# State-space stages: a quarter of the products with C move from VectorE to GpSimd, and the scan leaves those states in SBUF

## The chip, the cores and the metric

The kernel runs on one core of a Trainium2 chip. The metric is the device time of one execution of the whole program in microseconds (us), as the median of several runs. Engines are named as the profile does: PE is TensorE, DVE is VectorE, ACT is ScalarE, POOL is GpSimd, SP is SyncE, which here issues the DMAs.

## The reference

The program is a stack of four blocks, each with a mixer and a gate, over 8 sequences of 512 steps with 128 channels. Two of the mixers, called L0a and L2a here, are selective state-space layers with 256 inner channels and 16 states per channel. Their core is a recurrence in time:

```
def step(h, inp):
    d_t, B_t, C_t, u_t = inp
    dA = jnp.exp(d_t[:, :, None] * A)
    dBu = (d_t * u_t)[:, :, None] * B_t[:, None, :]
    h = dA * h + dBu
    y = jnp.einsum('bds,bs->bd', h, C_t)
    return (h, y)
...
y = jnp.swapaxes(ys, 0, 1) + u * D
y = y * jax.nn.silu(res)
out = y @ out_proj_w
```

Each of the 16 states of a channel has its own decay `dA` and input `dBu`; `y` sums over the states the product of the state with C.

## The kernel before

The function `mamba_net` makes one such stage and is called twice, for L0a near the start of the program and for L2a in its last quarter. The 256 channels are two halves d = 0 and 1 of 128 partitions; the 512 time steps lie along a row. For every sequence the kernel goes through the 16 states n, and for each (n, d) there are five steps on five places:

- ScalarE: `da = exp(delta * decay)` into PSUM (L2173), four slots, slot (2n + d) mod 4.
- GpSimd: `dbu = du * B` into SBUF (L2100), four slots. B and C of the sequence lie in `bc_all`, spread over all partitions by DMA in four quarters of four states.
- VectorE: the scan over time (L2218), which reads `da` from PSUM and `dbu` from SBUF and writes the states over `da` in PSUM.
- VectorE: the product with C, `hc = da * C` into SBUF (L2225), four slots.
- TensorE: an identity matmul that adds `hc` to `y` in PSUM (L2304).

What sets the order is the code: each engine has a program of its own, in which the states follow each other and the other work of the stage stands at fixed states. `back` is the work of a sequence's states and its end, `front` prepares the next sequence (norm, turn to channels, input projection, convolution taps, silus, projection to dt, B and C, the step size). VectorE does for each state two scans and then two products; GpSimd two products with B. Between the engines stand semaphores that count: GpSimd waits for the scan that frees a slot of `dbu` (two states before), VectorE's product for the matmul that frees a slot of `hc` (two states before), ScalarE's exponential for the product that frees a slot of `da`.

Some VectorE work besides the state loop is named in the prediction. After state 0 of the next sequence comes the end of the one before: `ty` (L2229), then the gate `yz` (L2233), and then the norm of the sequence to come, in L0a the square `sq` of the input (L2199) and in L2a its statistics (L2194). After state 1 follows the copy of the result out of PSUM (L2243). After state 13 comes the step size for the next sequence: `delta` twice (L2206) and `du` twice (L2209), released by ScalarE's logarithm (L2136). GpSimd has a short chain for the norm (L2081 to L2087) after its products of state 2. The DMA that refills a quarter of `bc_all` for the next sequence waits on SyncE's queue for the last product with C of that quarter.

Of the kernel before, what the change touches and what calls it, by code (L numbers as in the profile page):

```python
# [10 lines left out]
ALU = mybir.AluOpType  # L11
# [3 lines left out]
P = 128  # L15
C = 128
BATCH, SEQ = 8, 512
# [1903 lines left out]
def mamba_net(nc, g, name, w, center, residual):  # L1921
# [6 lines left out]
    D2 = inner // P  # L1928
# [4 lines left out]
    QUARTERS, QN = 4, states // 4  # L1933
    NS = list(range(states))
    ND = [(n, d) for n in NS for d in range(D2)]
    FRONT = ([("norm",), ("turn",)] + [("in", c) for c in range(D2)] + [("tap", i) for i in range(2 * D2)] +
             [("silus",), ("dbc",), ("dt",)])

# [7 lines left out]
    with stage(nc, name) as r:  # L1946
# [26 lines left out]
        bc_all = r.sb("bc_all", [P, QUARTERS, 2, QN, SEQ])  # L1973
        dbu = r.sb("dbu", [P, 4, SEQ])
        hc = r.sb("hc", [P, 4, SEQ])
        ty = r.sb("ty", [P, D2, SEQ])
        yz = r.sb("yz", [P, D2, SEQ])
        result = r.sb("result", [P, 2, TT, C])
        ring = r.banks("ring", [r.ps("ring0", [P, 512]), r.ps("ring1", [P, 512])], RING)
        da = r.ps("da", [P, 4, 512])  # L1980
# [9 lines left out]
        passed = r.sem("passed")  # L1990
# [4 lines left out]
        stepped = r.count("stepped", range(D2))  # L1995
        da_ready = r.count("da_ready", ND)
        dbu_ready = r.count("dbu_ready", ND)
        scanned = r.count("scanned", ND)
        hc_ready = r.count("hc_ready", ND)
        added = r.count("added", ND)  # L2000
        yz_ready = r.count("yz_ready", ["y"])
        out_full = r.count("out_full", ["o"])
# [27 lines left out]
        @block.sync  # L2030
        def _(e):
            r.give_credit(e)
            for dst, src in ((w_in, "w_in"), (w_x, "w_x"), (w_dt, "w_dt"), (w_out, "w_out"), (cols, "cols"), (ln, "ln"),
                             (a_log, "a_log")):
                e.dma_start(dst[:], w[src]).then_inc(loaded, 16)

            def store(b, par):
                e.wait_ge(*stored(b, "s"))
                e.dma_start(g.s_dram[bass.ds(b, 1)].rearrange("o (t p) c -> p (o t) c", p=P),
                            result[:, par]).then_inc(sent[par], 16)  # L2040
            def spread_bc(b, par):

                e.wait_ge(*ring.read(b, ("dbc",)))
                e.sem_inc(passed, 1)
                e.dma_start(bc_dram[par].rearrange("a n t -> (a n) t"), dbc[rank:rows, par]).then_inc(rows_out[par], 16)
                e.wait_ge(rows_out[par], (b - par) * 8 + 32)
                e.sem_inc(passed, 1)
                for i in range(QUARTERS):
                    if type(b) is not int or b:
                        e.wait_ge(*hc_ready(b - 1, (QN * i + QN - 1, D2 - 1)))  # L2050
                        e.sem_inc(passed, 1)
                    e.dma_start(bc_all[:, i].rearrange("p a n t -> p a (n t)"),
                                bc_dram[par:par + 1, :, QN * i:QN * i + QN].rearrange("o a n t -> o a (n t)").broadcast_to(
                                    [P, 2, QN * SEQ])).then_inc(bc_in[i], 16)

            for par in range(2):
                e.sem_inc(sent[par], 16)
                e.sem_inc(rows_out[par], 16)
            spread_bc(0, 0)
            spread_bc(1, 1)  # L2060
            with e.Fori(0, BATCH // 2 - 1) as i:
                store(i * 2, 0)
                spread_bc(i * 2 + 2, 0)
                store(i * 2 + 1, 1)
                spread_bc(i * 2 + 3, 1)
            store(BATCH - 2, 0)
            store(BATCH - 1, 1)
            for par in range(2):
                e.wait_ge(sent[par], 16 * (BATCH // 2 + 1))

        @block.gpsimd
        def _(e):
            e.memset(upad[:, :, 0:taps - 1], 0.0)
            e.memset(half[:], -0.5)
            e.memset(eps[:], EPS)
            e.drain().then_inc(zeroed, 1)

            def front(b, par, kind, key=None):
                if kind == "norm":
                    e.wait_ge(*measured(b, "m"))  # L2080
                    e.tensor_tensor(rstd[:], mv[:, :, 1], eps[:], ALU.add)  # L2081
                    e.drain()
                    e.tensor_tensor(rstd[:], rstd[:], half[:], ALU.pow)
                    e.drain()
                    e.tensor_tensor(shifted[:], rstd[:], mv[:, :, 0], ALU.mult)
                    e.drain()
                    e.tensor_scalar(shifted[:], shifted[:], -1.0, None, ALU.mult).then_inc(rstd_ready.sem, 1)  # L2087

            def back(b, par, kind, key=None):
                if kind == "state":  # L2090
                    n = key
                    for d in range(D2):
                        s = (2 * n + d) % 4
                        if d == 0:
                            if n == 0:
                                e.wait_ge(*stepped(b, D2 - 1))
                            if n % QN == 0:
                                e.wait_ge(bc_in[n // QN], b * 16 + 16)
                        e.wait_ge(*scanned(b, (n, d), 4))
                        e.tensor_tensor(dbu[:, s], du[:, par, d], bc_all[:, n // QN, 0, n % QN], ALU.mult).then_inc(dbu_ready.sem, 1)  # L2100

            sequences(e, front, back, after_state(norm=2, turn=3, silus=7, dbc=8, dt=11))

        @block.scalar
        def _(e):
# [59 lines left out]
            def back(b, par, kind, key=None):  # L2165
                if kind != "state":
                    return
                n = key
                if n == 0:
                    e.wait_ge(*stepped(b, D2 - 1))  # L2170
                for d in range(D2):
                    e.wait_ge(*hc_ready(b, (n, d), 4))
                    e.activation(da[:, (2 * n + d) % 4], delta[:, par, d], ACT.Exp,  # L2173
                                 scale=decay[:, d, n:n + 1]).then_inc(da_ready.sem, 1)

# [3 lines left out]
        def _(e):  # L2179
# [31 lines left out]
            def back(b, par, kind, key=None):  # L2211
                if kind == "state":
                    n = key
                    for d in range(D2):
                        i = 2 * n + d
                        e.wait_ge(*da_ready(b, (n, d)))
                        e.wait_ge(*dbu_ready(b, (n, d)))
                        e.tensor_tensor_scan(da[:, i % 4], da[:, i % 4], dbu[:, i % 4], 0.0, ALU.mult, ALU.add).then_inc(scanned.sem, 1)  # L2218
                    for d in range(D2):
                        i = 2 * n + d  # L2220
                        e.wait_ge(*scanned(b, (n, d)))
                        if d == 0 and n % QN == 0:
                            e.wait_ge(bc_in[n // QN], b * 16 + 16)
                        e.wait_ge(*added(b, (n, d), 4))
                        e.tensor_tensor(hc[:, i % 4], da[:, i % 4], bc_all[:, n // QN, 1, n % QN], ALU.mult).then_inc(hc_ready.sem, 1)  # L2225
                elif kind == "gated":
                    e.wait_ge(*added(b, ND[-1]))
                    for d in range(D2):
                        e.scalar_tensor_tensor(ty[:, d], uc[:, par, d], cols[:, d, taps + 2:taps + 3], y_ps[:, d],  # L2229
                                               ALU.mult, ALU.add)  # L2230
                    e.drain()
                    e.wait_ge(*out_full(b, "o", 1))
                    e.tensor_tensor(yz[:], ty[:], zs[:, par], ALU.mult).then_inc(yz_ready.sem, 1)  # L2233
                elif kind == "result":
                    e.wait_ge(*out_full(b, "o"))
                    dst, x = result[:, par], g.f[:, bass.ds(b * TT, TT), :]

                    e.wait_ge(sent[par], (b - par) * 8 + 16)
                    o = y_ps[:, 0].rearrange("p (t c) -> p t c", t=TT)
                    if residual:  # L2240
                        e.tensor_tensor(dst, o, x, ALU.add).then_inc(stored.sem, 1)
                    else:
                        e.tensor_copy(dst, o).then_inc(stored.sem, 1)  # L2243
# [4 lines left out]
        def _(e):  # L2248
# [49 lines left out]

            def back(b, par, kind, key=None):
                def add(n, d):  # L2300
                    e.wait_ge(*hc_ready(b, (n, d)))
                    if (n, d) == (0, 0):
                        e.wait_ge(*stored(b, "s", 1))
                    e.matmul(y_ps[:, d], g.ident[:], hc[:, (2 * n + d) % 4], start=n == 0, stop=n == states - 1).then_inc(added.sem, 1)  # L2304

                if kind == "state":
                    n = key
# [1713 lines left out]
```

## Time and profile before

| what | us |
|---|---|
| median of 3 runs | 8431.38 |
| lowest and highest of them | 8424.31, 8488.79 |
| the profiled execution, own time | 8455.97 |
| its span in the trace | 8454.1 |

Over the span the page gives PE 80% busy, DVE 66%, ACT 59% and POOL 50%. These are averages over stages that have different limits. The state-space stages take two pieces of the span: L0a from its first scan to its last product runs from 76 to 640 us and L2a from 6775 to 7337 us. Everything between and after them is other stages that the change does not touch. A sequence in the middle of L0a takes some 71.5 us from scan to scan of the same state.

In the rows below a time at the start of a line is the start in us from the span's begin, the next number how long the merged instructions took together, "x2" how many there are, and in brackets how long the engine was idle before and what released it.

### The profile page before, as it was taken

To read this page: it belongs to the slowest core of one execution; us is meant where nothing else is said; L and a number is where in the kernel's file an instruction comes from. 1 tells how busy PE (TensorE), PEld (TensorE's weight loads), DVE (VectorE), ACT (ScalarE), POOL (GpSimd) and SP (SyncE) were. 2 spreads that over 40 slices of the span, in tenths; PEclk is the share of its full clock that TensorE was granted. 3 is DMA by queue.
4 is the path that set the end of the run, shared out by engine and by line. 5 is a ranking of instruction groups with operands and counts; after the bars stand their busy time and mean duration, and the time that the engine had idled before them with its cause. 6 is when DMAs were issued, how large, how long until landed. Compare 5 with 4: busy or idle time off the path is not lost. (4 is left out here: it accounts for less than half of the span.)

```text
span 8454.1 us, 243652 instructions
## 1 busy us (share of the span) xinstructions
PE 6789.6 (80%) x92884; PEld 4792.7 (57%) x92884; DVE 5620.9 (66%) x11929; ACT 4975.8 (59%) x10706; POOL 4197.0 (50%) x3732
## 2 busy tenths in 40 slices
PE   5777999999999999999999599987888577633267
PEld 2325666666666666666666488885555323323245
DVE  6895776777677677677677377766667488735332
ACT  4545777777777777777777344436767554302122
POOL 4555665666566566566666245554444355430000
PEclk8888999999999999999999699998999788866578
DMA  3221111111111111111111200000000132321001
GB/s 126 120 98 52 40 41 50 40 38 49 42 41 49 41 38 48 42 41 46 43 41 39 74 5 5 6 13 22 15 23 16 39 146 108 149 68 52 21 0 30
DMA packets 234165, 413.24 MB, mean 49 GB/s; under 512 B 41944, under 2 KB 125360, under 8 KB 214128
## 3 DMA queue, kind: packets, MB, share of 16 engines
q1 hardware_dynamic: 225344, 377.76, 14.2%
q8 instruction: 742, 12.16, 0.6%
q10 hardware_dynamic: 1584, 15.21, 0.4%
q0 software_dynamic: 6144, 5.25, 0.4%
q14 instruction: 351, 2.88, 0.1%
HBM read 208.61 MB, written 32.18 MB: 28 GB/s over the span
## 5 line engine op out<-in xcount | busy, mean ns | idle before, releaser
L763 POOL TENSOR_TENSOR L0f_qr<-L0f_qs,L0f_table 128x512 f32<-128x512 f32 x776 | 989.2, 1275 | 461.9 <-ACT L0f_qs L804 358.9
L1018 PE MATMUL L0f_ring<-L0f_wqkv,L0f_hT 128*128 128x512 f32 x2324 | 1173.3, 611 | 42.2 <-ACT L0f_hT L799 37.5
L770 POOL TENSOR_TENSOR L0f_qr<-L0f_qr,L0f_m 128x512 f32<-128x512 f32 x776 | 984.9, 1269 | 162.2 <-issue 106.5
L834 ACT ACTIVATE L0f_scores<-L0f_scores,L0f_nmx,L0f_rn 128x64 f32<-128x64 f32 x3072 | 982.5, 400 | 132.0 <-DVE L0f_nmx L939 130.8
L1075 PEld LDWEIGHTS L0f_o<-L0f_pT,L0f_vmix 64*64 64x64 f32 x18480 | 759.1, 137 | 158.7 <-issue 136.0
L1075 PE MATMUL L0f_o<-L0f_pT,L0f_vmix 64*64 64x32 f32 x18480 | 801.4, 221 | 50.6 <-ACT L0f_pT L842 31.8
L1075 PE MATMUL L0f_o<-L0f_pT,L0f_vb 64*64 64x32 f32 x6160 | 750.6, 221 | 0.7 <-issue 0.4
L777 POOL TENSOR_TENSOR L0f_qr<-L0f_qr,L0f_rn 128x512 f32<-128x512 f32 x388 | 396.3, 1042 | 687.7 <-DVE L0f_rn L931 686.4
L908 DVE TENSOR_TENSOR L0f_m<-L0f_ring,L0f_table 128x512 f32<-128x512 f32 x776 | 524.0, 685 | 254.9 <-ACT L0f_qs L804 246.3
L1075 PEld LDWEIGHTS L0f_o<-L0f_pT,L0f_vb 64*64 64x64 f32 x6160 | 604.3, 137 | 2.3 <-issue 2.3
L916 DVE TENSOR_REDUCE L0f_ssq<-L0f_sq 128x8 f32<-128x512 f32 x776 | 509.6, 675 | 76.7 <-ACT L0f_sq L809 71.9
L804 ACT ACTIVATE L0f_qs<-L0f_ring 128x512 f32<-128x512 f32 x776 | 474.0, 611 | 140.2 <-PE L0f_ring L1018 131.7
L1018 PEld LDWEIGHTS L0f_ring<-L0f_wqkv,L0f_hT 128*128 128x128 f32 x2324 | 384.7, 191 | 287.5 <-issue 234.4
L1025 PE MATMUL L0f_ring<-const_ident,L0f_qr 128*128 128x128 f32 x3088 | 486.4, 280 | 49.4 <-DVE L0f_m L908 44.5
L850 ACT ACTIVATE L0f_oT<-L0f_o 128x512 f32<-128x512 f32 x385 | 238.1, 618 | 472.6 <-PE L0f_o L1075 472.6
L1025 PEld LDWEIGHTS L0f_ring<-const_ident,L0f_qr 128*128 128x128 f32 x3088 | 355.6, 141 | 282.9 <-issue 184.4
L809 ACT ACTIVATE L0f_sq<-L0f_qs 128x512 f32<-128x512 f32 x776 | 484.9, 646 | 3.6 <-DVE L0f_ssq L916 3.2
L1085 PEld LDWEIGHTS L0f_ring<-L0f_wo,L0f_oT 128*128 128x128 f32 x3088 | 373.3, 197 | 118.9 <-issue 118.9
L2100 POOL TENSOR_TENSOR L0a_dbu<-L0a_du,L0a_bc_all 128x512 f32<-128x512 f32 x256 | 319.7, 1270 | 231.8 <-DVE L0a_da L2218 201.1
L2100 POOL TENSOR_TENSOR L2a_dbu<-L2a_du,L2a_bc_all 128x512 f32<-128x512 f32 x256 | 319.2, 1268 | 231.2 <-DVE L2a_da L2218 199.6
L1085 PE MATMUL L0f_ring<-L0f_wo,L0f_oT 128*128 128x128 f32 x3088 | 393.3, 282 | 0.8 <-ACT L0f_oT L850 0.8
L945 DVE TENSOR_REDUCE L0f_sums<-L0f_scores 128x8 f32<-128x512 f32 x384 | 265.5, 691 | 192.6 <-ACT L0f_scores L834 181.1
(538 smaller groups left out, 17117.0 us busy)
## 6 DMA issues: line engine op xcount, KB each, us to landing
L0f_vmix<-L0f_vb SPq DMA_DIRECT2D x768, 128.0 KB, 2.5
L0a_bc_all<-L0a_bc_rows SPq DMA_DIRECT2D x32, 2048.0 KB, 11.4
L2a_bc_all<-L2a_bc_rows SPq DMA_DIRECT2D x32, 2048.0 KB, 11.3
L0f_vmix<-L0f_vb SPq DMA_DIRECT2D x672, 64.0 KB, 2.0
L1f_vmix<-L1f_vb SPq DMA_DIRECT2D x96, 128.0 KB, 2.4
L0f_wqkv<-L_ffn_wqkv_dram SPq DMA_DIRECT2D x7, 1536.0 KB, 6.2
L2f_parts<-L2f_zero ACTq DMA_DIRECT2D x8, 1088.0 KB, 11.4
n_s<-mixer_out SPq DMA_DIRECT2D x32, 256.0 KB, 5.0
```

The lines of the kernel that those rows point to most:

```text
L763: e.tensor_tensor(rotated, qs[:, q % QN], spread(cos, 1, 8), ALU.mult).then_inc(cosed.sem, 1)
L770: e.tensor_tensor(rotated, rotated, m2[:, q % SN], ALU.add).then_inc(added.sem, 1)
L804: e.activation(qs[:, q % QN], ring.at(step)[:], ACT.Copy).then_inc(copied.sem, 1)
L809: e.activation(sq[:, q % SN], qs[:, q % QN], ACT.Square).then_inc(squared.sem, 1)
L834: a = e.activation(s_ps[:, s, h, j], s_ps[:, s, h, j], ACT.Exp, bias=nmx[:, s, col:col + 1], scale=rn[:, tt, 2 * u, col:col + 1])
L908: e.tensor_tensor(m2[:, q % SN].rearrange("p h (a d) -> p h a d", a=2), swapped, spread(sin, 1, 8).rearrange("p h (a d) -> p h a d", a=2), ...
L916: e.tensor_reduce(ssq[:, tt % 2, slot(step)], sq[:, q % SN], AX.X, ALU.add).then_inc(summed.sem, 1)
L1018: e.matmul(bank[:], hT[:, tt * P:tt * P + P], wqkv[:, layer % 2, col:col + 512], start=True, stop=True).then_inc(full, 1)
L1025: a = e.transpose(bank[:, j * P:j * P + P], qr[:, tt % 2, 2 * c + "qk".index(what), 2 * j:2 * j + 2, :], g.ident[:])
L1075: a = e.matmul(o_ps[half, j, cols], values, pT[half, s, j, cols], start=True, stop=True)
L1085: a = e.matmul(bank[:, 0:C], oT[:, tt % 2, j, :], wo[:, j, :], start=j == 0, stop=j == pairs - 1)
L2100: e.tensor_tensor(dbu[:, s], du[:, par, d], bc_all[:, n // QN, 0, n % QN], ALU.mult).then_inc(dbu_ready.sem, 1)
```

## The change

For the even states and the second half of the channels, (n, 1) with n even, the scan writes the states into a new SBUF tile `hs` (two slots) instead of over `da` in PSUM. The product with C of these eight of the 32 (n, d) of a sequence is made by GpSimd, from `hs` and `bc_all` into the same slot of `hc`; VectorE makes the other 24. In GpSimd's program the moved product of state n stands behind the two products with B of state n + 1. It waits for the scan and for the matmul that frees the slot of `hc`. The matmul waits for a count of GpSimd's (`hc_pool_ready`) instead of VectorE's. The exponential for these (n, d) waits for the scan two states before instead of the product. The refill of a quarter of `bc_all` waits for the last GpSimd product of the quarter as well. The pieces of the diff below are in the order of the code: the tile and the counts, SyncE, GpSimd, ScalarE, VectorE, TensorE.

```
+    ND_POOL = [(n, D2 - 1) for n in NS if n % 2 == 0]
+    ND_DVE = [k for k in ND if k not in ND_POOL]
...
+        hs = r.sb("hs", [P, 2, SEQ])
...
-        hc_ready = r.count("hc_ready", ND)
+        hc_ready = r.count("hc_ready", ND_DVE)
+        hc_pool_ready = r.count("hc_pool_ready", ND_POOL)
...
+                        e.wait_ge(*hc_pool_ready(b - 1, (QN * i + QN - 2, D2 - 1)))
+                        e.sem_inc(passed, 1)
...
+                    if n % 2:
+                        m, d = n - 1, D2 - 1
+                        e.wait_ge(*added(b, (m, d), 4))
+                        e.wait_ge(*scanned(b, (m, d)))
+                        e.tensor_tensor(hc[:, (2 * m + d) % 4], hs[:, (m // 2) % 2], bc_all[:, m // QN, 1, m % QN],
+                                        ALU.mult).then_inc(hc_pool_ready.sem, 1)
...
-                    e.wait_ge(*hc_ready(b, (n, d), 4))
+                    if (n, d) in ND_POOL:
+                        e.wait_ge(*scanned(b, (n, d), 4))
+                    else:
+                        e.wait_ge(*hc_ready(b, (n, d), 3))
...
-                        e.tensor_tensor_scan(da[:, i % 4], da[:, i % 4], dbu[:, i % 4], 0.0, ALU.mult, ALU.add).then_inc(scanned.sem, 1)
+                        if (n, d) in ND_POOL:
+                            e.wait_ge(*hc_pool_ready(b, (n, d), 2))
+                        h = hs[:, (n // 2) % 2] if (n, d) in ND_POOL else da[:, i % 4]
+                        e.tensor_tensor_scan(h, da[:, i % 4], dbu[:, i % 4], 0.0, ALU.mult, ALU.add).then_inc(scanned.sem, 1)
                     for d in range(D2):
+                        if (n, d) in ND_POOL:
+                            continue
...
-                    e.wait_ge(*hc_ready(b, (n, d)))
+                    e.wait_ge(*(hc_pool_ready if (n, d) in ND_POOL else hc_ready)(b, (n, d)))
```

How GpSimd's program moves, states 0 to 4 of L0a's first sequence with the norm's chain of four short instructions after state 2 (later sequences have the same order). First before, then changed:

```order
L2100 TENSOR_TENSOR L0a_dbu<-L0a_du,L0a_bc_all 128x512 [waits L0a_scanned,L0a_bc_in0,L0a_stepped]
L2100 TENSOR_TENSOR L0a_dbu<-L0a_du,L0a_bc_all 128x512 [waits L0a_scanned] x5
L2081 TENSOR_TENSOR L0a_rstd<-L0a_mv,L0a_eps 128x4 [waits L0a_measured]
L2083 TENSOR_TENSOR L0a_rstd<-L0a_rstd,L0a_half 128x4
L2085 TENSOR_TENSOR L0a_shifted<-L0a_rstd,L0a_mv 128x4
L2087 TENSOR_SCALAR L0a_shifted<-L0a_shifted 128x4
L2100 TENSOR_TENSOR L0a_dbu<-L0a_du,L0a_bc_all 128x512 [waits L0a_scanned] x2
```

```order
L2106 TENSOR_TENSOR L0a_dbu<-L0a_du,L0a_bc_all 128x512 [waits L0a_scanned,L0a_bc_in0,L0a_stepped]
L2106 TENSOR_TENSOR L0a_dbu<-L0a_du,L0a_bc_all 128x512 [waits L0a_scanned] x3
L2111 TENSOR_TENSOR L0a_hc<-L0a_hs,L0a_bc_all 128x512 [waits L0a_scanned,L0a_added]
L2106 TENSOR_TENSOR L0a_dbu<-L0a_du,L0a_bc_all 128x512 [waits L0a_scanned] x2
L2087 TENSOR_TENSOR L0a_rstd<-L0a_mv,L0a_eps 128x4 [waits L0a_measured]
L2089 TENSOR_TENSOR L0a_rstd<-L0a_rstd,L0a_half 128x4
L2091 TENSOR_TENSOR L0a_shifted<-L0a_rstd,L0a_mv 128x4
L2093 TENSOR_SCALAR L0a_shifted<-L0a_shifted 128x4
L2106 TENSOR_TENSOR L0a_dbu<-L0a_du,L0a_bc_all 128x512 [waits L0a_scanned] x2
L2111 TENSOR_TENSOR L0a_hc<-L0a_hs,L0a_bc_all 128x512 [waits L0a_scanned,L0a_added]
```

The product `hc<-hs` has come in behind the products with B of state 1 and stands ahead of those of state 2; a second one stands behind those of state 3. Each pair of states has five instead of four products on this queue.

How VectorE's program moves, states 12 to 14 of the same sequence with the step size for the next one between 13 and 14 (the scan is called SCALAR_TENSOR_TENSOR in this listing, and `bc_in3` is the load of the last quarter of `bc_all`). First before, then changed:

```order
L2218 SCALAR_TENSOR_TENSOR L0a_da<-L0a_da,L0a_dbu 128x512 [waits L0a_dbu_ready,L0a_da_ready] x2
L2225 TENSOR_TENSOR L0a_hc<-L0a_da,L0a_bc_all 128x512 [waits L0a_added,L0a_bc_in3,L0a_scanned]
L2225 TENSOR_TENSOR L0a_hc<-L0a_da,L0a_bc_all 128x512 [waits L0a_added,L0a_scanned]
L2218 SCALAR_TENSOR_TENSOR L0a_da<-L0a_da,L0a_dbu 128x512 [waits L0a_dbu_ready,L0a_da_ready] x2
L2225 TENSOR_TENSOR L0a_hc<-L0a_da,L0a_bc_all 128x512 [waits L0a_added,L0a_scanned] x2
L2206 SCALAR_TENSOR_TENSOR L0a_delta<-L0a_v,L0a_ln 128x512 [waits L0a_logged]
L2206 SCALAR_TENSOR_TENSOR L0a_delta<-L0a_v,L0a_ln 128x512
L2209 TENSOR_TENSOR L0a_du<-L0a_delta,L0a_uc 128x512 x2
```

```order
L2236 SCALAR_TENSOR_TENSOR L0a_da<-L0a_da,L0a_dbu 128x512 [waits L0a_dbu_ready,L0a_da_ready]
L2236 SCALAR_TENSOR_TENSOR L0a_hs<-L0a_da,L0a_dbu 128x512 [waits L0a_hc_pool_ready,L0a_dbu_ready,L0a_da_ready]
L2245 TENSOR_TENSOR L0a_hc<-L0a_da,L0a_bc_all 128x512 [waits L0a_added,L0a_bc_in3,L0a_scanned]
L2236 SCALAR_TENSOR_TENSOR L0a_da<-L0a_da,L0a_dbu 128x512 [waits L0a_dbu_ready,L0a_da_ready] x2
L2245 TENSOR_TENSOR L0a_hc<-L0a_da,L0a_bc_all 128x512 [waits L0a_added,L0a_scanned] x2
L2221 SCALAR_TENSOR_TENSOR L0a_delta<-L0a_v,L0a_ln 128x512 [waits L0a_logged]
L2221 SCALAR_TENSOR_TENSOR L0a_delta<-L0a_v,L0a_ln 128x512
L2224 TENSOR_TENSOR L0a_du<-L0a_delta,L0a_uc 128x512 x2
```

The second scan of state 12 writes `hs`, and the second product of that state is gone from this queue; state 13 and the step size stand as before.

## Rows read from the trace of the kernel before

**Rows 1.** Windows of one L0a sequence: stretch and length, then busy us (x instructions).

```profile
core 0: us, PE busy (x) PEld busy (x) DVE busy (x) ACT busy (x) POOL busy (x), PEclk, DMA share, GB/s
144.94:171.17 26.23, 18.18 (x48) 8.99 (x46) 25.27 (x32) 10.24 (x18) 16.66 (x17) 0.87 0.24 91
171.17:199.88 28.71, 25.22 (x57) 9.82 (x56) 21.37 (x24) 20.39 (x28) 15.27 (x13) 1.00 0.28 111
199.88:216.41 16.53, 10.52 (x13) 3.82 (x14) 16.45 (x20) 6.18 (x10) 9.61 (x8) 0.69 0.46 194
```

**Rows 2.** Timeline of VectorE in the second stretch: states 9 and 12.

```profile
185.98 0.69 DVE L2225 TENSOR_TENSOR L0a_hc<-L0a_da,L0a_bc_all 128x512 f32<-128x512 f32 x1 [1.53 <-PE L0a_y L2304]
...
199.88 2.35 DVE L2218 TENSOR_TENSOR_SCAN L0a_da<-L0a_da,L0a_dbu 128x512 f32<-128x512 f32 x2 [4.77 <-ACT L0a_da L2173]
```

**Rows 3.** Timeline of VectorE in the first stretch: states 4 and 5.

```profile
164.23 2.34 DVE L2218 TENSOR_TENSOR_SCAN L0a_da<-L0a_da,L0a_dbu 128x512 f32<-128x512 f32 x2
166.48 1.26 DVE L2225 TENSOR_TENSOR L0a_hc<-L0a_da,L0a_bc_all 128x512 f32<-128x512 f32 x2
167.66 2.34 DVE L2218 TENSOR_TENSOR_SCAN L0a_da<-L0a_da,L0a_dbu 128x512 f32<-128x512 f32 x2
```

**Rows 4.** Timeline of GpSimd in the same states.

```profile
165.53 2.50 POOL L2100 TENSOR_TENSOR L0a_dbu<-L0a_du,L0a_bc_all 128x512 f32<-128x512 f32 x2 [0.93 <-DVE L0a_da L2218]
```

**Rows 5.** Views of tiles of L0a: duration in ns as min/median/max, first and last start.

```profile
L2218 DVE TENSOR_TENSOR_SCAN L0a_da<-L0a_da,L0a_dbu x256: 1201/1218/1232, 76.2 to 637.2; 128x512 f32<-128x512 f32 x128
L2225 DVE TENSOR_TENSOR L0a_hc<-L0a_da,L0a_bc_all x256: 669/674/694, 78.5 to 638.9; 128x512 f32<-128x512 f32 x128
```

```profile
L2100 POOL TENSOR_TENSOR L0a_dbu<-L0a_du,L0a_bc_all x256: 1260/1268/1718, 74.8 to 631.7; 128x512 f32<-128x512 f32 x128
```

**Rows 6.** Timeline of TensorE and VectorE around state 2, in L0a and in L2a.

```profile
156.95 3.99 PE L2304 MATMUL L0a_y<-L0a_hc,const_ident 128*128 128x512 f32 x5 [2.34 <-DVE L0a_result L2243]
```

```profile
160.20 0.69 DVE L2225 TENSOR_TENSOR L0a_hc<-L0a_da,L0a_bc_all 128x512 f32<-128x512 f32 x1 [0.56 <-PE L0a_y L2304]
```

```profile
6859.18 0.69 DVE L2225 TENSOR_TENSOR L2a_hc<-L2a_da,L2a_bc_all 128x512 f32<-128x512 f32 x1 [1.02 <-PE L2a_y L2304]
```

**Rows 7.** The square in L0a: timeline of the first sequence, and the line's view.

```profile
79.72 1.79 DVE L2199 SCALAR_TENSOR_TENSOR L0a_sq<-f 128x512 f32<-128x512 f32 x1
```

```profile
74.81 7.83 POOL L2100 TENSOR_TENSOR L0a_dbu<-L0a_du,L0a_bc_all 128x512 f32<-128x512 f32 x6 [30.54 <-DVE L0a_du L2209]
```

```profile
L2199 DVE SCALAR_TENSOR_TENSOR L0a_sq<-f x8: 683/684/1791, 40.6 to 513.9; 128x512 f32 x6, 128x512 f32<-128x512 f32 x2
```

**Rows 8.** The delta step: timelines with and without GpSimd beside it, and the line's view.

```profile
72.06 1.29 DVE L2206 SCALAR_TENSOR_TENSOR L0a_delta<-L0a_v,L0a_ln 128x512 f32<-128x512 f32 x2 [30.01 <-ACT L0a_ln L2136]
```

```profile
206.75 1.51 DVE L2206 SCALAR_TENSOR_TENSOR L0a_delta<-L0a_v,L0a_ln 128x512 f32<-128x512 f32 x2
208.34 1.29 DVE L2209 TENSOR_TENSOR L0a_du<-L0a_delta,L0a_uc 128x512 f32<-128x512 f32 x2
```

```profile
204.62 2.49 POOL L2100 TENSOR_TENSOR L0a_dbu<-L0a_du,L0a_bc_all 128x512 f32<-128x512 f32 x2 [0.94 <-DVE L0a_da L2218]
```

```profile
L2206 DVE SCALAR_TENSOR_TENSOR L0a_delta<-L0a_v,L0a_ln x16: 677/688/918, 72.1 to 570.8; 128x512 f32<-128x512 f32 x16
```

**Rows 9.** A line of the attention stage that reads two SBUF tensors of 128x8.

```profile
L939 DVE SCALAR_TENSOR_TENSOR L0f_nmx<-L0f_mx,L0f_rn x384: 166/474/1289, 706.5 to 4682.5; 128x8 f32<-128x8 f32 x192
```

**Rows 10.** Timelines of VectorE and GpSimd from state 0 to state 1.

```profile
144.94 2.33 DVE L2218 TENSOR_TENSOR_SCAN L0a_da<-L0a_da,L0a_dbu 128x512 f32<-128x512 f32 x2
147.19 1.26 DVE L2225 TENSOR_TENSOR L0a_hc<-L0a_da,L0a_bc_all 128x512 f32<-128x512 f32 x2
148.37 1.39 DVE L2229 SCALAR_TENSOR_TENSOR L0a_ty<-L0a_uc,L0a_cols,L0a_y 128x512 f32<-128x512 f32 x2
149.84 1.23 DVE L2233 TENSOR_TENSOR L0a_yz<-L0a_ty,L0a_zs 128x1024 f32<-128x1024 f32 x1
150.98 0.69 DVE L2199 SCALAR_TENSOR_TENSOR L0a_sq<-f 128x512 f32 x1
```

```profile
146.24 2.49 POOL L2100 TENSOR_TENSOR L0a_dbu<-L0a_du,L0a_bc_all 128x512 f32<-128x512 f32 x2 [0.93 <-DVE L0a_da L2218]
```

## The prediction, made before the changed kernel had run

> **What bounds the kernel now.** I began with the page's busy shares and slices, which only say that no engine is full over the whole span; the change touches the two state-space stages alone, L0a and L2a, at both ends of the trace. I cut one steady sequence of L0a into three stretches (the windows view [rows 1]), chosen from VectorE's timeline. From the first scan of state 0 to the last product of state 5 (26.23 us) VectorE is busy 25.27 us. From there to the first scan of state 12 (28.71 us) it is busy 21.37 and TensorE 25.22. From there to the next sequence's state 0 (16.53 us) VectorE is busy 16.45. So VectorE sets the pace in the first and third stretch, TensorE and ScalarE in the second. The timeline shows that in the second stretch: VectorE waits 1.53 us for a matmul of y and then 4.77 us for ScalarE's exponentials [rows 2].
>
> In the paced stretches a state is two scans and two products with C: 2.25 us from the first scan to the first product, 1.18 us for two products, 3.43 us in all [rows 3]. A product is thus worth 0.59 us of VectorE. GpSimd makes two products with B per state: 2.50 us for two, then 0.93 us idle until a scan frees a slot [rows 4]. One lasts 1.27 us by the tile's view [rows 5], so two follow each other at 2.50 - 1.27 = 1.23 us.
>
> **The change, part by part.** Per pair of states VectorE loses one product of four: 6.86 - 0.59 = 6.27 us. GpSimd gets a fifth: 5 x 1.23 = 6.15 us. That nearly fills it, but it still keeps up. Count from the start of the even state's first scan: the second scan ends near 2.35 (2.34 for two [rows 3]); GpSimd starts the moved product some 0.1 us later, at 2.45, then four products with B, done at 4.95, 6.18, 7.41 and 8.64 (2.45 + 1.23 + 1.27, and 1.23 more each). The scans that want them start at 6.27, 7.40, 9.11 and 10.24, so each has 1.2 us or more to spare. The moved product replaces one that VectorE finished 2.25 + 0.59 + 0.67 = 3.51 after the same zero; GpSimd finishes at 3.72, so the identity matmuls come no more than 0.2 us later.
>
> No scan with its output in SBUF stands in the trace. Bounds: reading PSUM and writing SBUF is what the product with C does, at 0.67 us steadily (669 to 694 ns [rows 5]) beside a working GpSimd; so I price the write at nothing either way, between a gain and a loss of 0.1 us per scan (8 of them a sequence, 5 on the path). ScalarE's exponentials for the moved slots wait for the scan instead of the product, which is earlier. SyncE gets one more wait per quarter of bc_all, on a GpSimd product of the state before the one it already waits for; it is met first. Both cost nothing.
>
> Gain by stretch: three products in the first (states 0, 2, 4), two in the third (12, 14): 5 x 0.59 = 2.95 us. Those of 6, 8 and 10 only lengthen the waits of [rows 2]. In state 2 VectorE now waits for TensorE with its second product, 0.56 us in this sequence and 1.02 in L2a [rows 6]; that product goes to GpSimd, which waits in its place, with the products with B of state 4 queued behind it. TensorE starts these matmuls slowly, five in 3.99 us [rows 6], and state 3's products meet the same matmuls, so I take half, 0.3 us. Gain: 3.25 us.
>
> **What is paid back.** GpSimd is busy where it used to be idle, and some VectorE instructions do not go beside it. In the first sequence the square of x (f times f, both inputs from SBUF) took 1.79 us where its median is 0.684; GpSimd was working through six products, from 74.81 to 82.64 [rows 7]. One of them lasted 1.718, the longest [rows 5]. Six at 1.23 put the running one's end at 74.81 + 4 x 1.23 + 1.27 = 81.0, some 1.25 after the square began: it was held about 1.1, GpSimd's rest less 0.14, and the next GpSimd product then stretched by 0.45. The delta step agrees: two instructions from two SBUF tensors each took 1.51 together beside GpSimd (done at 207.11, 0.36 later) and 1.29 without: 0.22 held, again the rest less 0.14 [rows 8]. A far stage shows the bound: a 128x8 instruction of two SBUF inputs takes 166 ns at least, 1289 at most [rows 9], so up to 1.12 us held. Scans and products with C read one operand from PSUM and show none of it [rows 5].
>
> The Trainium skill says the same: "SBUF — State Buffer", section Who interferes with whom, lets a VectorE instruction with two SBUF inputs contend with a GpSimd instruction that reads SBUF, and one with a single SBUF input not; the rows agree. "Perfetto Trace Analysis", section Optimizing Scalar/DVE Operations, concludes that moving work between these two engines might not help because they share a port; taken whole it gives 8431 here.
>
> Now place by place. State 0 to 1: the y gate yz reads ty and zs, both SBUF. Today GpSimd is done (146.24 + 2.49 = 148.73) before yz at 149.84 [rows 10], 4.90 after the scan at 144.94. After: yz is issued at 4.90 - 0.59 = 4.31. GpSimd: moved product 2.45, then the products with B of state 2 at 3.68 to 4.95 and from 4.91. yz is held 4.95 - 4.31 - 0.14 = 0.50 and ends at 6.04; the second product, held in turn, ends about 1.12 later (as after the square: 82.6 against 81.51), 7.16. In L0a the square comes 1.14 after yz, at 5.95, and is held 1.07 more. L2a takes statistics of one SBUF tensor there, and I hold them at nothing. Cost: 0.50 in both, 1.07 more in L0a.
>
> The delta step, zero at the scan of state 12: issued at 206.75 - 199.88 = 6.87 today [rows 2, 8], 6.28 after. GpSimd by then: 2.45 moved product, state 14's at 3.68 and 4.91, state 15's at 6.14 to 7.41. The first delta is held 7.41 - 6.28 - 0.14 = 0.99 and ends at 7.96; state 15's second product ends near 9.08. The second delta, issued at 6.28 + 0.61 + 0.99 = 7.88, is held 1.06. Then GpSimd waits for the scan of state 14 and the du products run free. Cost 2.05, less today's 0.22: 1.83.
>
> Sum per sequence: L0a 3.25 - 0.50 - 1.07 - 1.83 = -0.15; L2a 3.25 - 0.50 - 1.83 = 0.92. Times eight each: -1.2 + 7.4, about 6 us saved. The profiled execution took 8455.97 us (span 8454.1), 24.6 above the median 8431.38 of the three runs; it would become 8450, and the median 8425.
>
> **The rivals.** One: VectorE is hardly held, because it gets its turn before GpSimd's next product, or GpSimd is not where I put it. For it: the deltas miss or meet a product by 0.14 us (6.28 against 6.14). Against: the square lost just such a turn. The time: 3.25 + 0.22 a sequence times 16, 55 us saved, 8376. Two, to the other side: GpSimd, now nearly full, stands in front of every VectorE instruction with two SBUF inputs, the du products too. At 1.12 each, six in L0a and five in L2a, less 0.22: 6.5 and 5.4 paid against 3.25, so 8 x 3.25 + 8 x 2.15 = 43 us lost, 8474. It decides against the change from 3.25 us held per sequence on, three full products. Against it: after state 15's products GpSimd has nothing it may start before state 14's scan. Three: GpSimd becomes the pace of the loop. From 6.27 / 5 = 1.25 us between its products the pair grows; at the 1.72 of [rows 5] for the moved one alone the pair takes 4 x 1.23 + 1.72 = 6.64, which leaves 0.22 of 0.59; with five on the path 1.85 more is lost per sequence, 30 us in all: 8455. For it: the slack is only 0.12 us a pair; against: 0.67 and 1.27 are steady in their rows.
>
> **How the numbers follow.** Forecast 0.5, own range 8405 to 8445 (the scan's write at 0.1 us either way is 8 us, a held place more or less 8 to 16). Rival one 0.2, two 0.15, three 0.15. The range 8378 to 8460 leaves out half of rival one and most of rival two, under 2 in 10. A measurement tells about 1%, 84 us, from no change. All VectorE could save, 128 products at 0.59 and the waits, is about 84 us, and rival two loses 43: faster 0.03, same 0.93, slower 0.04.
>
> **What would show it.** In the changed trace: the product with C on VectorE 192 times a stage, none lost in length; the delta step's median near 1.7 us instead of 0.688, yz near 1.7 instead of 1.23, L0a's square near 1.75 instead of 0.684; the first stretch shorter by about 0.5 us in L0a and 1.6 in L2a, the second unchanged, the third longer by 0.65. Scans into SBUF of another length, or delta and yz unheld, would prove the sum wrong; so would VectorE waiting for GpSimd's products with B inside the loop.

## The result and the profile after

The changed kernel took 8410.99 us (median of 20 runs; 8433.57 for 20 runs of the kernel before): a ratio of 0.9972, 95% interval 0.9964 to 0.9981, or 16 to 30 us less. (One of its 20 runs took 9449.85 us, at a granted TensorE clock of 0.71 where the others show 0.91; it is left out of the ratio.) The profiled execution took 8431.24 us with a span of 8429.4, against 8455.97 and 8454.1 before. The time lies in the stated range, 8405 to 8445 us. That alone says little, since the 8433.57 us of the kernel before lie in it too: the range would have held without any gain. The saving of 22.6 us is nearly four times the 6 us forecast, so the mechanism has to be judged by the rows of each stretch.

The same three stretches of the same L0a sequence as in [rows 1], changed kernel (stretch and length, then busy us with instructions, the granted clock of TensorE, DMA):

```profile
144.61:171.27 26.66, 20.47 (x48) 10.17 (x47) 25.12 (x29) 10.24 (x18) 21.01 (x19) 0.71 0.24 89
171.27:199.98 28.71, 25.82 (x58) 9.82 (x56) 19.38 (x21) 20.39 (x28) 21.00 (x18) 1.00 0.28 115
199.98:217.11 17.13, 9.45 (x12) 3.80 (x13) 17.05 (x18) 6.17 (x10) 10.46 (x9) 0.63 0.43 180
```

The second is 28.71 us as before, with VectorE's busy time 2 us lower: as forecast, products saved there only lengthen a wait. The third went from 16.53 to 17.13: two products saved, and more than that paid back. In the first VectorE lost three instructions, yet the stretch is not shorter here.

Views of tiles of the changed kernel (ns, min/median/max), beside [rows 5, 7, 8]: the scans, the products with C on VectorE and on GpSimd, then the delta step, the square and the y gate:

```profile
L2236 DVE TENSOR_TENSOR_SCAN L0a_da<-L0a_da,L0a_dbu x192: 1201/1221/1232, 77.5 to 634.8; 128x512 f32<-128x512 f32 x192
L2236 DVE TENSOR_TENSOR_SCAN L0a_hs<-L0a_da,L0a_dbu x64: 1194/1198/1224, 78.7 to 631.9; 128x512 f32<-128x512 f32 x64
L2245 DVE TENSOR_TENSOR L0a_hc<-L0a_da,L0a_bc_all x192: 665/676/694, 79.9 to 636.5; 128x512 f32<-128x512 f32 x192
L2111 POOL TENSOR_TENSOR L0a_hc<-L0a_hs,L0a_bc_all x64: 1260/1267/1716, 81.0 to 633.6; 128x512 f32<-128x512 f32 x64
L2221 DVE SCALAR_TENSOR_TENSOR L0a_delta<-L0a_v,L0a_ln x16: 685/1678/1750, 73.4 to 573.5; 128x512 f32<-128x512 f32 x16
L2214 DVE SCALAR_TENSOR_TENSOR L0a_sq<-f x8: 693/1750/1756, 40.7 to 516.6; 128x512 f32 x6, 128x512 f32<-128x512 f32 x2
L2253 DVE TENSOR_TENSOR L0a_yz<-L0a_ty,L0a_zs x8: 1226/1682/1741, 149.1 to 640.1; 128x1024 f32<-128x1024 f32 x8
```

The three instructions with two SBUF inputs are held as forecast (by their medians): delta 0.688 to 1.678 us, square 0.684 to 1.750, yz 1.23 to 1.682. Scans and products keep their length; a scan into SBUF is 0.02 us shorter than one into PSUM.

VectorE and GpSimd of the changed kernel around yz and the square (start us, us), beside [rows 10]:

```profile
147.62 1.41 DVE L2249 SCALAR_TENSOR_TENSOR L0a_ty<-L0a_uc,L0a_cols,L0a_y 128x512 f32<-128x512 f32 x2
149.10 1.49 DVE L2253 TENSOR_TENSOR L0a_yz<-L0a_ty,L0a_zs 128x1024 f32<-128x1024 f32 x1
150.52 1.75 DVE L2214 SCALAR_TENSOR_TENSOR L0a_sq<-f 128x512 f32 x1
```
```profile
147.02 1.27 POOL L2111 TENSOR_TENSOR L0a_hc<-L0a_hs,L0a_bc_all 128x512 f32<-128x512 f32 x1
148.25 3.47 POOL L2106 TENSOR_TENSOR L0a_dbu<-L0a_du,L0a_bc_all 128x512 f32<-128x512 f32 x2
```

GpSimd's two products with B take 3.47 instead of 2.49 us. They overlap VectorE's yz and square, and each of the two sides gets longer where the other one runs: they wait for each other in turn. The delta step shows the same, beside [rows 8]:

```profile
206.25 3.32 DVE L2221 SCALAR_TENSOR_TENSOR L0a_delta<-L0a_v,L0a_ln 128x512 f32<-128x512 f32 x2
209.64 1.29 DVE L2224 TENSOR_TENSOR L0a_du<-L0a_delta,L0a_uc 128x512 f32<-128x512 f32 x2
```
```profile
203.62 5.40 POOL L2106 TENSOR_TENSOR L0a_dbu<-L0a_du,L0a_bc_all 128x512 f32<-128x512 f32 x4
```

It is issued 6.27 us after state 12's scan (forecast 6.28), its two instructions take 3.32 us instead of 1.51, and du, behind GpSimd's last product, is not held (1.29).

**Where the gain lies.** Each sequence from its first scan to the next one's, summed (us, both traces; the last ends with its last product):

| | first | middle six | last | stage |
|---|---|---|---|---|
| L0a before | 68.77 | 434.67 | 59.96 | 563.40 |
| L0a after | 67.08 | 438.14 | 54.40 | 559.62 |
| L2a before | 67.53 | 434.83 | 58.24 | 560.59 |
| L2a after | 66.67 | 427.86 | 53.93 | 548.45 |

The stages save 3.8 and 12.1, together 15.9 us. The middle sequences give 3.5 of that (forecast 6 x (0.92 - 0.15) = 4.6), the four at the edges 12.4 (forecast 2 x (0.92 - 0.15) = 1.5). Two stages sum to 1124.0 us before; in the traces of before_again, tile_only and code_shift (below), whose state loops are the same, they sum to 1123.8, 1122.7 and 1125.7. So a sum of one trace is good to some 2 us, and the 15.9 stand clear of that. L0a's last sequence, before and then after:

```profile
579.62:605.29 25.67, 17.20 (x42) 8.50 (x40) 24.09 (x30) 7.97 (x13) 15.02 (x13) 0.80 0.24 92
605.29:625.79 20.50, 11.83 (x25) 4.04 (x24) 20.50 (x25) 7.73 (x13) 14.88 (x13) 1.00 0.01 1
625.79:639.59 13.80, 8.02 (x18) 2.69 (x16) 13.79 (x17) 3.41 (x6) 5.34 (x5) 1.00 0.00 0
```
```profile
582.75:605.86 23.11, 16.75 (x43) 7.60 (x41) 22.84 (x27) 7.97 (x13) 18.56 (x15) 0.84 0.27 102
605.86:624.54 18.68, 14.05 (x25) 4.41 (x24) 18.68 (x22) 7.72 (x13) 18.68 (x16) 0.91 0.00 1
624.54:637.14 12.60, 8.56 (x17) 2.54 (x16) 12.60 (x15) 3.44 (x6) 10.31 (x9) 1.00 0.00 1
```

It has no next sequence to prepare, so VectorE is busy all of the second stretch and the three products of states 6, 8 and 10 save 1.82 us there too; with no delta step the third falls by 1.20 instead of rising by 0.60.

### The profile page after: what moved, and what is told of

It is laid out like the page before. It is cut to its first block and busy times, and to the rows that moved or that the text cites. A ratio compares the mean times of both kernels' runs of the same rounds, so it can differ in the third digit from the quotient of the medians.

```text
span 8429.4 us, 243708 instructions
## 1 busy us (share of the span) xinstructions
PE 6797.0 (81%) x92820; PEld 4797.6 (57%) x92884; DVE 5580.3 (66%) x11801; ACT 4981.9 (59%) x10706; POOL 4368.1 (52%) x3860
## 5 line engine op out<-in xcount | busy, mean ns | idle before, releaser
L2324 PE MATMUL L0a_y<-L0a_hc,const_ident 128*128 128x512 f32 x512 | 295.7, 721 | 123.8 <-DVE L0a_hc L2245 93.7
L2324 PE MATMUL L2a_y<-L2a_hc,const_ident 128*128 128x512 f32 x512 | 288.4, 707 | 120.2 <-DVE L2a_hc L2245 99.2
## 6 DMA issues: line engine op xcount, KB each, us to landing
L2f_parts<-L2f_zero ACTq DMA_DIRECT2D x8, 1088.0 KB, 12.1
```

## The experiments

Theory: what the change gives is what VectorE saves in the stretches where it sets the pace, less what a running GpSimd product holds of VectorE's two-SBUF-input instructions. The rivals put the holds down to the new waits or the scans into SBUF, or the gain to something else. First, each hold taken away alone.

**dt_free.** GpSimd's products with B of state 15 wait until the delta step is done:

```
   if d == 0:
       ...
+  if n == states - 1 and d == 0 and (type(b) is not int or b < BATCH - 1):
+      e.wait_ge(*stepped(b + 1, D2 - 1))
   e.wait_ge(*scanned(b, (n, d), 4))
```

> The changed kernel, with one wait more on GpSimd: its products with B of state 15 wait until VectorE's delta and du for the next sequence are done. The theory (VectorE's instructions with two SBUF inputs are held until the running GpSimd product ends): delta falls from a median near 1.68 us back to 0.69, the stretch from the scan of state 12 to the next state 0 from 17.13 to about 15.1 us, 7 sequences in each of two stages, so about 28 us under the changed kernel, 8383 us. The rival (the third stretch is longer because GpSimd's queue is full and its products come late): the products come later still, VectorE waits for those of state 15, and the stretch stays at 17 us or grows; 8411 us or more.

Measured: 8384.51 us, ratio 0.9940 (0.9925 to 0.9955). The delta step and the third stretch:

```profile
L2223 DVE SCALAR_TENSOR_TENSOR L0a_delta<-L0a_v,L0a_ln x16: 680/683/693, 72.5 to 557.0; 128x512 f32<-128x512 f32 x16
338.75:353.84 15.09, 8.44 (x13) 3.07 (x14) 15.02 (x19) 6.17 (x10) 9.75 (x8) 0.77 0.50 210
```

Delta and the stretch come out as the theory says: the stretch falls from 17.13 to 15.09, 2.04 us for a hold that the sum put at 2.05 (1.83 and today's 0.22).

**yz_free.** GpSimd's part of the next sequence's norm comes before its products with B of state 2 instead of behind them; it waits there for VectorE's statistics, so it is idle while yz and the square run:

```
-sequences(e, front, back, after_state(norm=2, turn=3, silus=7, dbc=8, dt=11))
+sequences(e, front, back, after_state(norm=1, turn=3, silus=7, dbc=8, dt=11))
```

> The changed kernel, with GpSimd's short norm chain ahead of its products with B of state 2 instead of behind them, so that these start only after VectorE has gone past yz and the square. The theory: yz falls from 1.68 to 1.23 us, the square in L0a from 1.75 to 0.69, the first stretch of a middle sequence in L0a from 26.5 to 25.0 us and in L2a from 24.8 to 24.4; some 12 us under the changed kernel, 8399 us, less where VectorE then waits for TensorE's slow first matmuls instead. The rival: the products of state 2 come late for the scan, and the first stretch stays or grows.

Measured: 8401.20 us, 0.9961 (0.9947 to 0.9974). yz and square, then the first stretch of L0a's fourth and sixth sequences:

```profile
L2253 DVE TENSOR_TENSOR L0a_yz<-L0a_ty,L0a_zs x8: 1225/1225/1246, 148.2 to 626.4; 128x1024 f32<-128x1024 f32 x8
L2214 DVE SCALAR_TENSOR_TENSOR L0a_sq<-f x8: 685/686/1180, 40.4 to 504.6; 128x512 f32 x6, 128x512 f32<-128x512 f32 x2
286.44:310.29 23.85, 15.88 (x44) 8.62 (x44) 23.44 (x28) 9.34 (x16) 17.40 (x18) 0.86 0.22 89
428.29:453.29 25.00, 18.25 (x45) 9.38 (x45) 23.69 (x28) 9.41 (x16) 17.56 (x18) 0.73 0.21 85
```

Unheld, both have their old lengths (medians). The mean first stretch of L0a's middle sequences falls from 26.47 to 24.33, of L2a's from 24.79 to 24.21. The two rows differ in VectorE's idle time (0.41 and 1.31, length less busy), and the clock granted to TensorE goes with it (0.86 and 0.73); which of the two causes the other is not shown.

**both_free.** Both edits.

> Both edits together. The theory: the two gains are at different places of a sequence and add up, about 40 us under the changed kernel, 8371 us, 0.7% under the kernel before. The rival: GpSimd has nowhere left to put its five products, and VectorE waits for products with B instead of for the port; 8411 us.

Measured: 8370.48 us, 0.9931 (0.9918 to 0.9945). It is the fastest kernel here, 62 us under before and some 40 under the change. By the traces the two state-space stages take 42.0 us less than in the changed kernel, where the single edits save 31.6 (dt_free) and 15.6 (yz_free): the gains add up to within 5 us.

**only_6_8_10, only_12_14, only_2_to_10.** Only some states' products move; tile hs, slots and waits follow the list:

```
-ND_POOL = [(n, D2 - 1) for n in NS if n % 2 == 0]
+ND_POOL = [(n, D2 - 1) for n in (6, 8, 10)]      # or (12, 14), or (2, 4, 6, 8, 10)
```

> Only the products of states 6, 8 and 10 are moved. The theory (the second stretch is paced by TensorE and ScalarE): that stretch stays at 28.71 us in the seven sequences of each stage that have a next one, and only the last sequence gains 1.8 us in each stage, so 8430 us, no change from the kernel before. The rival (a moved product is worth 0.59 us wherever it stands): 3 x 0.59 x 16 = 28 us, 8405 us.

> Only the products of states 12 and 14 go to GpSimd; those of 0 to 10 stay on VectorE. Theory (each product off VectorE in a paced stretch gives 0.59 us, and a full GpSimd holds the delta step for 1.8 us): from state 12's first scan to the next sequence 17.1 us instead of 16.53, the two stretches before it as in the kernel before; the last sequence of a stage has no delta step and its third stretch falls from 13.80 to 12.60. Sum: 14 x 0.60 - 2 x 1.2 = about 6 us slower than before, near 8439 where before is 8433. Rival (the hold has nothing to do with the products moved here, and the two products are simply saved): 16 x 1.2 = 19 us faster, 8414, with the delta step at 0.69 us a piece.

> The products of states 2, 4, 6, 8 and 10 go to GpSimd; those of 0, 12 and 14 stay, so that GpSimd is idle again where yz, the square and the delta step run. Theory: delta step 0.69 us a piece, yz 1.23, square 0.69; third stretch 16.5, second 28.7, first 25.3 in both stages (26.5 less two products at 0.59). Middle sequences 12 x 1.2 = 14 us, first and last of each stage together 2 x (1.2 + 1.2 + 1.8) = 8: about 23 us under before, 8410, as much as the whole change although three of the eight products are left. Rival (VectorE is not the pace of the first stretch any more once GpSimd has a fifth product there): 26.5 stays, only the last sequences gain, about 8429.

Measured: 8419.18 (0.9985, 0.9975 to 0.9994), 8434.90 (0.9993, 0.9983 to 1.0003) and 8390.77 (0.9942, 0.9925 to 0.9959). By the traces the first saves 3.0 us in the two stages, near the 3.6 expected, and its middle sequences stay within 1.1 us a stage. Its total dropped by 5 to 21 us, for which these 3.0 and another 3.6 in L3a (code_shift, below) are enough. In the second the delta step is held (median 1.683 us) and the third stretch is 17.1, as expected: two products saved and a loss made of it; the stages cost 2.9 us, the total shows no difference. The third's stages save 26.8 (expected 23), its third stretch 16.54:

```profile
287.46:313.09 25.63, 17.38 (x43) 9.32 (x44) 24.29 (x29) 9.42 (x16) 16.31 (x16) 0.73 0.21 83
341.81:358.35 16.54, 9.99 (x13) 3.84 (x14) 16.46 (x20) 6.18 (x10) 9.60 (x8) 0.63 0.44 186
```

So five moved products of eight gain more than all eight. Its four runs put it 35 to 63 us under before, where the stages and the shorter L3a (code_shift, below) make 30: at least 5 us of that are not accounted for.

**spare_product.** The kernel before with one idle GpSimd product per pair at the place of the moved one; VectorE's work is untouched:

```
 for d in range(D2):
     ...
     e.tensor_tensor(dbu[:, s], du[:, par, d], ...
+if n % 2:          # behind both products with B of the odd state
+    e.wait_ge(*scanned(b, (n - 1, D2 - 1)))
+    e.tensor_tensor(idle_out[:, (n // 2) % 2], idle_in[:, 0], idle_in[:, 1], ALU.mult)
```

> The kernel before, with one product more on GpSimd per pair of states at the place of the moved one, from an idle tile into an idle tile; nobody waits for it and VectorE's work is the same. Theory (a running GpSimd product holds a VectorE instruction with two SBUF inputs for its rest less 0.14 us): the delta step is issued at 6.87 us after state 12's scan, beside state 15's products, and is held 0.4 + 1.06 instead of 0.22, third stretch 17.8 instead of 16.53; yz is issued within 0.05 us of a GpSimd product's end, held between 0 and 1.1; the square in L0a up to 1.07. Sum 14 x 1.24 + 7 x (0 to 1.1) x 2 + 7 x (0 to 1.07): 17 to 40 us slower than before, 8450 to 8473, middle 8462. Rival (the holds come from the new waits or the scans into SBUF, not from GpSimd's work): no change, 8433, delta at 0.69 a piece.

Measured: 8465.06 us, 1.0027 (1.0015 to 1.0038), slower. Delta step, yz, and the first and third stretch of L0a's fourth sequence:

```profile
L2212 DVE SCALAR_TENSOR_TENSOR L0a_delta<-L0a_v,L0a_ln x16: 684/1056/1751, 72.3 to 583.5; 128x512 f32<-128x512 f32 x16
L2239 DVE TENSOR_TENSOR L0a_yz<-L0a_ty,L0a_zs x8: 1225/2312/2318, 151.4 to 657.3; 128x1024 f32<-128x1024 f32 x8
295.50:323.22 27.72, 17.38 (x45) 8.87 (x44) 26.47 (x31) 9.41 (x16) 18.53 (x18) 0.75 0.19 76
351.94:369.68 17.74, 9.88 (x13) 3.79 (x14) 17.66 (x20) 6.17 (x10) 11.05 (x9) 0.62 0.43 182
```

The third stretch is 1.21 longer than 16.53 (expected 1.24), and yz is held 1.09 (2.312 less 1.226). No scan goes into SBUF here and nobody waits for the product, so GpSimd's work alone makes the holds. The square was not held (median 0.678): of the "up to 1.07" expected here nothing came.

**before_again.** The kernel before in another execution.

> The kernel before, unchanged, in another execution. Of the 24.7 us between the two profiled spans, 15.9 lie in the two state-space stages by their sequences and 8.8 outside, above all in the stage behind L2a (287.0 us against 275.6) and in L3a (250.7 against 246.5). Theory: those 8.8 belong to the one execution that was profiled; here the sequences of L0a and L2a again sum to 563 and 561 us within 2, while the stage behind L2a takes near 276. Rival: the change reaches beyond its stages; then that stage takes 287 and L3a 250.7 here too.

Its sequences sum to 563.15 and 560.65 us, within 0.3 of the first trace, and its span is 8433.4, 20.7 shorter. The stage behind L2a takes 278.7 here, so its 287.0 belonged to that one execution. L3a takes 250.6 again: that part of the theory falls, since all kernels with moved products have 244.7 to 247.4. (Stage times here run from the first instruction that names a tile of the stage, for L3a one called L3a_, to the end of the last.)

**tile_only and code_shift.** For L3a, the kernel before with tile hs and its counter set up but unused, and with twelve tiny VectorE instructions more ahead of each state-space stage:

```
+hs = r.sb("hs", [P, 2, SEQ])                      # tile_only
+hc_pool_ready = r.count("hc_pool_ready", [(n, D2 - 1) for n in NS if n % 2 == 0])

+shift = r.sb("shift", [P, 12])                    # code_shift
 e.memset(mv[:, :, 0], 0.0)
+for k in range(12):
+    e.memset(shift[:, k:k + 1], 0.0)
```

> The kernel before with the tile hs and the counter hc_pool_ready set up and never used; every instruction stays as it was. Asked is why L3a, which the change does not touch, takes 250.6 to 250.7 us in the kernel before (twice) and with a spare GpSimd product, and 244.7 to 247.4 in all six kernels that have moved products. Theory A (VectorE's program is shorter, so that later instructions stand elsewhere in it): L3a 250.7 as before, and VectorE idle 1.9 us in sum ahead of the eight squares L3ak_ksq. Theory B (places in SBUF or numbers of semaphores): L3a near 246.5, 0.7 us ahead of the squares. Total 8433 by A, 8429 by B.

> The kernel before with twelve more VectorE instructions (a 128x1 memset each) ahead of each of the two state-space stages, once per stage, so that VectorE's program is longer from there on; they cost about 12 x 0.06 = 0.7 us a stage. Theory A (the place of later instructions in VectorE's program): the idle time ahead of the squares L3ak_ksq moves away from 1.9 us, and L3a from 250.7 by some us, in either direction. Theory B (SBUF or semaphores): L3a 250.7 and 1.9 us as before. Should it stay as before, A is weakened but not out, since a shift by this number may change nothing.

Both take the same time as before: 0.9998 (0.9988 to 1.0007) and 0.9995 (0.9985 to 1.0005). VectorE's idle time ahead of the eight squares of L3a's keys, with what ended it (us, times), in before_again:

```profile
L3374 DVE TENSOR_TENSOR L3ak_ksq<-L3ak_kb x8: 692/692/693, 7669.0 to 7721.8; 128x512 f32<-128x512 f32 x8
  issue: 1.9, 8
```

and in code_shift and the changed kernel, where no such wait stands:

```profile
L3377 DVE TENSOR_TENSOR L3ak_ksq<-L3ak_kb x8: 691/691/693, 7669.1 to 7718.0; 128x512 f32<-128x512 f32 x8
```
```profile
L3394 DVE TENSOR_TENSOR L3ak_ksq<-L3ak_kb x8: 691/692/694, 7666.4 to 7716.8; 128x512 f32<-128x512 f32 x8
```

L3a takes 250.4 us with tile_only and 245.7 with code_shift (the total cannot tell so little). So hs and its counter are not the cause, and twelve more instructions of VectorE far ahead of L3a are enough to make it some 5 us shorter. That fits theory A, the place of L3a's instructions in VectorE's program. It is one shift by one number, it brought a tile of its own (48 bytes a partition), and the waits ahead of the squares make up only 1.9 of these 5 us: how the place acts is not shown.

## Why the prediction was right, and its size too small

- **What bounds the kernel** held: the second stretch is 28.71 in both kernels, and only_6_8_10 gains 1.1 us at most in the six middle sequences of a stage.
- **The holds** were right in place and size: delta 2.04 of 2.05 (dt_free); yz 0.46 and the square 1.07 by their medians, of 0.50 and 1.07. Rival one needed them to miss; spare_product shows that they come from GpSimd's work alone. Rival two fell with du (1.29 for the pair, unheld).
- **GpSimd as the pace** (rival three) fell: the moved product's median is 1.267 us. The test is the last sequence's second stretch, where no other engine sets the pace: its three pairs take 18.68 us, 6.23 a pair (forecast 6.27), and VectorE is busy in all of it, so it never waits for GpSimd there. After a stage's first scan the changed trace has three scans that wait for a product with B, for 1.9 to 2.0 us each; all three stand at the start of a fourth or sixth sequence, where the kernel before has idle times of 1.9 to 2.2 us as well, so they are no cost of the change. (They are most of why L0a's third and fifth sequence take 73.3 and 74.2 us before the change and not some 71.5.)
- **The write of the scan**, priced at nothing, is worth 0.02 us in the scan's favour.
- **The 0.3 us of TensorE's wait** held in L2a (first stretch 1.72 shorter, forecast 1.57) but not in L0a: 0.03 instead of 0.50. VectorE's mean wait for the matmuls of y in this stretch of L0a's middle sequences is 0.72 us before and 0.79 after. In yz_free it is 0.22, and the stretch is 2.14 shorter (26.47 to 24.33) where the two holds by themselves make 1.52. But dt_free, in which yz and the square stay held, has 0.26 too. So this wait comes and goes with what GpSimd and VectorE do elsewhere in the sequence; what brings it back in L0a is not shown.
- **The step that failed** is "times eight each". A middle sequence was priced eight times. But the first sequence has no yz to do, and its square was held before the change already [rows 7]. The last has no delta step and no square, and VectorE sets the pace of its second stretch too, so the three products of states 6, 8 and 10 count there. With the prediction's own terms the two first sequences give 2 x (3.25 - 1.83) = 2.8 us and the two last 2 x (3.25 + 3 x 0.59 - 0.50) = 9.0, together 11.9 where 1.5 was put; 12.4 were measured. With the 4.6 of the middle ones the sum would have been 16.5 us, and the stages saved 15.9. Part of that agreement is luck: L0a's middle sequences lost 3.5 us (forecast 0.9) and L2a's gained 7.0 (forecast 5.5). The views of the first and the last sequence would have shown the step before the change was run.
- **Outside the stages** nothing was forecast. L3a gives 250.6 - 246.5 = 4.1 us (code_shift). With the stages' 15.9 that makes 20, inside the measured 16 to 30.

The Trainium skill's "SBUF — State Buffer", section Who interferes with whom, has VectorE instructions with two SBUF inputs contend with a GpSimd instruction that reads SBUF, and those with one such input not. This case's rows agree: the delta step, the square and yz were held, the scans and products were not. The Trainium skill's "Perfetto Trace Analysis", section Optimizing Scalar/DVE Operations, says that offloading between the two engines might not help; taken whole it would have had no gain here. The measured gain is 0.28%, and 0.69% with the contending instructions kept apart.

## What to carry to other kernels

Before moving work to a partly idle engine, list the other engine's instructions that were held beside it in a trace, and lay both timelines over each other there: here 2 us a sequence hung on two products with B that could as well come after the delta step. Price the first and the last pass of a loop by themselves; with eight passes they can carry most of the gain. And move only what stays clear of such places: five products of eight gained more than eight, and three of the five (states 6, 8 and 10) gain only in the last pass, because elsewhere TensorE and ScalarE set the pace beside them.

## What the hardware showed beyond the forecast

- A held pair costs both sides: two GpSimd products took 3.47 us beside yz and the square, 2.49 without [rows 10]; four took 5.40 beside the delta step, where four at 1.23 make 4.9.
- With twelve instructions of VectorE added, and in every kernel with moved products, 8 waits (1.9 us in sum) ahead of the squares of a later stage are gone, and that stage is 3 to 6 us shorter; a comparison of two kernels below 0.1% can hang on that.
